# Two dense attentions with their TensorE work regrouped in pairs, and the norm ahead of the first of them moved into the feed-forward stage before it

**Trace summary.** The page is one execution under the profiler, slowest core; times in us unless marked ns, Lnnn a source line. Parts: engine busy times, 40 slices in busy tenths (PEclk is TensorE's granted clock), DMA queues, the critical chain, the costliest instruction groups (busy, mean ns, idle before and its releaser), DMA issues. The chain is left out here.

```text
span 1553.8 us, 27460 instructions
## 1 busy us (share of the span) xinstructions
PE 1350.4 (87%) x9166; PEld 1004.6 (65%) x9166; DVE 987.2 (64%) x3022; ACT 884.2 (57%) x2570; POOL 488.4 (31%) x856
## 2 busy tenths in 40 slices
PE   2599999999999895896789999798799898899889
PEld 1488888889889783695444444486455675445467
DVE  4699999999999514435468996323257345777241
ACT  2288888888888601421457778441675423557631
POOL 3244444444444122344330000344012341123343
PEclk9799999999999997997969999998899798789899
DMA  4010010010000002100000000001100100000000
GB/s 172 4 32 16 16 30 15 15 30 15 15 31 2 1 0 86 69 0 7 1 1 2 2 2 2 1 1 40 58 1 2 41 1 7 2 2 3 2 1 28
DMA packets 20355, 29.51 MB, mean 19 GB/s; under 512 B 3984, under 2 KB 17056, under 8 KB 19872
## 3 DMA queue, kind: packets, MB, share of 16 engines
q1 hardware_dynamic: 20256, 28.23, 5.6%
HBM read 26.91 MB, written 1.05 MB: 18 GB/s over the span
## 5 line engine op out<-in xcount | busy, mean ns | idle before, releaser
L2108 ACT ACTIVATE arena<-ps 128x512 f32<-128x512 f32 (+3 forms) x384 | 184.4, 582 | 57.6 <-PE ps L1842 57.3
L1961 DVE TENSOR_REDUCE btlow<-ps 128x1 f32<-128x512 f32 x256 | 159.4, 684 | 43.8 <-PE ps L1833 43.7
L753 ACT ACTIVATE h_probs<-h_probs,h_recip 128x256 f32<-128x256 f32 (+1 forms) x256 | 107.8, 468 | 36.8 <-DVE h_recip L632 33.0
L683 POOL TENSOR_TENSOR xn<-xn,h_cross 128x128 f32<-128x128 f32 x128 | 65.5, 511 | 196.9 <-DVE h_cross L615 196.9
L613 DVE SCALAR_TENSOR_TENSOR xn<-h_qkv,h_rs,arena 128x128 f32<-128x128 f32 x256 | 107.9, 422 | 2.3 <-POOL h_rs L690 2.3
L690 POOL TENSOR_TENSOR h_rs<-h_ms,a_power 128x2 f32<-128x2 f32 x128 | 90.7, 709 | 10.0
L538 PE MATMUL ps<-ident,h_probs 128*128 128x128 f32 x432 | 72.4, 283 | 19.1 <-ACT h_probs L753 18.2
L1833 PE MATMUL ps<-btst 48*128 48x512 f32 x256 | 82.2, 465 | 3.0 <-ACT btst L2071 0.8
L519 PE MATMUL ps<-a_wh,xl 128*128 128x384 f32 x256 | 83.4, 407 | 0.9 <-PEq L285 0.9
L744 ACT ACTIVATE xn<-h_qkv 128x128 f32<-128x128 f32 x256 | 78.7, 324 | 4.6 <-DVE h_qkv L604 4.6
L727 ACT ACTIVATE h_probs<-ps,h_negmax 128x256 f32<-128x256 f32 (+1 forms) x128 | 58.9, 460 | 34.1 <-DVE xn L645 33.4
(11 more groups left out here) (412 smaller groups left out, 3642.3 us busy)
## 6 DMA issues: line engine op xcount, KB each, us to landing
a_w<-in_wqkv SPq DMA_DIRECT2D x16, 384.0 KB, 3.1
a_bias<-in_bqkv SPq DMA_DIRECT2D x16, 192.0 KB, 3.3
a_wo<-in_wo SPq DMA_DIRECT2D x1, 2048.0 KB, 11.8
f_raw<-in_w_gu SPq DMA_DIRECT2D x4, 512.0 KB, 9.9
i_gu<-in_wq_gu SPq DMA_DIRECT2D x1, 1408.0 KB, 6.1
arena<-in_b_win SPq DMA_DIRECT2D x1, 1280.0 KB, 6.5
x<-in_x SPq DMA_DIRECT2D x1, 1024.0 KB, 5.3
a_mask<-in_mask_a SPq DMA_DIRECT2D x1, 1024.0 KB, 8.7
```

Source lines behind the costliest of these rows:

```text
L753: ins = nc.scalar.activation(probs[:, m % 2, c0:c1], probs[:, m % 2, c0:c1], ACT.Copy, scale=recip[:, m % 2, j:j + 1])
L1961: nc.vector.tensor_reduce(tops[:, h, t, c:c + 1], scores, AX.X, ALU.max).then_inc(piece_read, 1)
L2108: nc.scalar.activation(probs[b % PROBS][:, e, c0:BANK], ps[:, bank_of("st", i), c0:BANK], ACT.Exp, scale=float(DH) ** -0.5).then_inc(exp_r ...
```

**Starting point.**

| what | value |
|---|---|
| median of 3 runs | 1554.23 us (1553.11 to 1555.49) |
| the profiled execution, its own time | 1555.36 us |
| its span in the profile | 1553.8 us |
| busy share of the span | TensorE 87%, VectorE 64%, ScalarE 57%, GpSimd 31% |
| mean granted clock of TensorE | 0.926 of full speed |
| attention b, granted clock in 720-740, 740-760, 760-780, 780-800, 800-840 us | 0.68, 0.83, 1.00, 0.77, 0.73 |
| attention b, steps, 840 to 960 us: busy of 120 us | TensorE 117.48, VectorE 108.68, ScalarE 92.48, clock 1.00 |
| attention c, first part, 1280 to 1320 and 1320 to 1360 us, granted clock | 0.83, 0.79 |
| attention c, 1365 to 1460 us: idle of VectorE before its maxima | 14.3 + 2.5 us |

**Reference program.**

```python
# x: (1, 1024, 256) float32; 16 heads of 16
x = x + sparse_and_local(layernorm(x))
x = x + hadamard_ffn(layernorm(x))            # 256 -> 1024 -> 256
x = x + L0_attn_b(layernorm(x))
x = x + hadamard_ffn(layernorm(x))
x = x + lightning_attn(layernorm(x))
x = x + int8_ffn(layernorm(x))                # 256 -> 704 -> 256
x = x + L1_attn_b(layernorm(x))
x = x + int8_ffn(layernorm(x))

def L0_attn_b(X):
    Xn = layernorm(X) * ln_w + ln_b
    Q, K, V = split(Xn @ W_in)
    Q, K = rope(Q), rope(K)
    probs = softmax(Q @ K.T / sqrt(16))
    return (probs @ V) @ W_out + X

def L1_attn_b(x):
    q, k, v = split(x @ W_in + b_in)
    scores = where(causal, -inf, q @ k.T) / sqrt(16)
    return (softmax(scores) @ v) @ W_out + b_out
```

**Patch.** It has five parts and an order.

1. Pieces, and transposed scores, are issued in pairs: both banks are claimed first, and then both matmuls are issued.
2. The first four projections come ahead of all stacks; the two halves of the values are computed behind the first two stacks, in banks of their own; the late projections are whole and placed after pieces 3, 7, 15 and 35, the stacks after pieces 13, 19 and 27, and the last one goes to steps 1 and 2.
3. In attention b, too, VectorE places pairs 1 and 3 of each early stack, and ScalarE pairs 0 and 2.
4. After piece 35 one matmul into bank 7 whose result nobody reads follows each pair, and four follow the last pair.
5. The second norm ahead of attention b becomes a second `TileNorm` in f1, tile by tile, and VectorE instead of GpSimd adds the epsilon in every `TileNorm`.

Within a step the order on TensorE, and in the ring, was: transposed, pieces, transposed, pieces. It becomes: pieces, transposed, pieces, transposed.

```diff
+        dve.wait_ge(self.aggr_ready, t + 1)
+        self.nc.vector.tensor_scalar(self.rs[:, t:t + 1], self.mv[:, t, 1:2], EPS_LN, None, ALU.add).then_inc(self.var_ready, 1)
 
     def pool_rstd(self, pool, t):
 
         rs = self.rs[:, t:t + 1]
-        pool.wait_ge(self.aggr_ready, t + 1)
-        self.nc.gpsimd.tensor_scalar(rs, self.mv[:, t, 1:2], EPS_LN, 1.0, ALU.add, ALU.mult).then_inc(self.var_ready, 1)
         pool.wait_ge(self.var_ready, t + 1)
...
-    def vector_norm(self, dve, t):
+    def vector_norm(self, dve, t, free=None):
         dve.wait_ge(self.rstd_ready, t + 1)
+        if free is not None:
+            dve.wait_ge(free, t + 1)
         self.nc.vector.tensor_scalar(self.nat[:, t, :], self.x[:, t, :], self.mv[:, t, 0:1], self.rs[:, t:t + 1],
                                      ALU.subtract, ALU.mult).then_inc(self.norm_ready, 1)
 
     def pool_also(self, pool, t):
         if self.also:
             pool.wait_ge(self.norm_ready, t + 1)
-            self.nc.gpsimd.tensor_tensor(self.x[:, t, :], self.x[:, t, :], self.nat[:, t, :], ALU.add)
+            self.nc.gpsimd.tensor_tensor(self.x[:, t, :], self.x[:, t, :], self.nat[:, t, :], ALU.add).then_inc(self.also_added, 1)
 
...
                     norm.vector_norm(dve, n - 2)
-                if norm and n >= 3:
+                if second and 0 <= n - 2 < T:
+                    second.vector_stats(dve, n - 2, norm.norm_ready)
+                if norm and 0 <= n - 3 < T:
                     norm.vector_low(dve, n - 3)
+                if second and 0 <= n - 3 < T:
+                    second.vector_norm(dve, n - 3, norm.also_added)
+                if second and n >= 4:
+                    second.vector_low(dve, n - 4)
 
...
                     norm.pool_also(pool, n - 2)
+                if second and n >= 2:
+                    second.pool_rstd(pool, n - 2)
...
-    PROJECT_AT = {0: (4, 0), 1: (4, 1), 4: (5, 0), 5: (5, 1), 10: (6, 0), 11: (6, 1), 14: (7, 0), 15: (7, 1)}
-    VALUES_AT = {2: (0, 0), 3: (0, 1), 8: (1, 0), 9: (1, 1)}
-    SELECT_AT = {6: (4, 0), 7: (4, 1), 12: (5, 0), 13: (5, 1), 18: (6, 0), 19: (6, 1)}
-    SELECT_IN = {2: (7, 0), 3: (7, 1)}
+    PROJECT_AFTER = {3: 4, 7: 5, 15: 6}
+    STACK_AFTER = {13: 4, 19: 5, 27: 6}
+    STACK_IN = {1: (7, 0), 2: (7, 1)}
+    TURN_AFTER, LAST_PROJECT = 33, 35
 
 
     def placed_by(i, pair):
 
-        if causal and i < SOON and pair % 2:
+        if i < SOON and pair % 2:
             return placed_too, i * PAIRS // 2 + pair // 2 + 1
-        return placed, (i * PAIRS // 2 + pair // 2 + 1 if causal and i < SOON else
-                        i * PAIRS + pair + 1 - (SOON * PAIRS // 2 if causal else 0))
+        return placed, i * PAIRS // 2 + pair // 2 + 1 if i < SOON else i * PAIRS + pair + 1 - SOON * PAIRS // 2
 
     PARTS = [(g, n) for g in range(H // GROUP) for n in ((1, 0) if causal else (0, 1))]
     NU = len(PARTS)
...
     def on_diagonal(n, j):
         return causal and j >= PER * n
 
...
-    for i in range(SOON + 1):
-        if i < SOON:
-            project_takes(i)
-        if i >= 1:
-            for pair in range(PAIRS):
-                takes(("select", (i - 1) * PAIRS + pair), pair)
+    for i in range(SOON):
+        project_takes(i)
+    for i in range(SOON):
+        for pair in range(PAIRS):
+            takes(("select", i * PAIRS + pair), pair)
+        if i < 2:
+            takes(("values", i), PROJ + 2 * i, PROJ + 2 * i + 1)
     early = 0
     for e in range(DUE[0]):
         takes(("piece", e), early % EARLY_RING)
...
         if e == TURN_AFTER:
             takes(("x", 0), early % EARLY_RING)
             early += 1
-        at = slot_of(e)
-        if at in PROJECT_AT and PROJECT_AT[at][1] == 0:
-            project_takes(PROJECT_AT[at][0])
-        if at in VALUES_AT and VALUES_AT[at][1] == 0:
-            takes(("values", VALUES_AT[at][0]), PROJ, PROJ + 1)
-        if at in SELECT_AT:
-            i, part = SELECT_AT[at]
-            for pair in (2 * part, 2 * part + 1):
-                takes(("select", i * PAIRS + pair), 6 + pair % 2)
+        if e in STACK_AFTER:
+            for pair in range(PAIRS):
+                takes(("select", STACK_AFTER[e] * PAIRS + pair), 6 + pair % 2)
+        if e in PROJECT_AFTER:
+            project_takes(PROJECT_AFTER[e])
+        if e == LAST_PROJECT:
+            project_takes(7)
     takes(("out", 0), OUT)
     taken = 0
     for b in range(len(ALL) + 2):
         ring = []
         if b < len(ALL):
-            ring += [("st", b * GROUP), ("st", b * GROUP + 1), *(("piece", e) for e in first_pieces(b)),
-                     ("st", b * GROUP + 2), ("st", b * GROUP + 3), *(("piece", e) for e in other_pieces(b))]
-        if b in SELECT_IN:
-            i, part = SELECT_IN[b]
+            ring += [*(("piece", e) for e in first_pieces(b)), ("st", b * GROUP), ("st", b * GROUP + 1),
+                     *(("piece", e) for e in other_pieces(b)), ("st", b * GROUP + 2), ("st", b * GROUP + 3)]
+        if b in STACK_IN:
+            i, part = STACK_IN[b]
             ring += [("select", i * PAIRS + 2 * part), ("select", i * PAIRS + 2 * part + 1)]
...
+            value_bias(0)
+            value_bias(1)
             late_unit(4)
-            value_bias(0)
             late_unit(5)
-            value_bias(1)
...
-            def piece(e):
-                h, t, c, wide = PIECES[e]
-                bank = claim("piece", e)
+            def piece(*both):
+
+                for e in both:
+                    claim("piece", e)
+                e = both[0]
+                h = PIECES[e][0]
                 if e == 0 or PIECES[e - 1][0] // 2 != h // 2:
                     pe.wait_ge(*placed_by(h // 8 * SOON + SOON - 1, h // 2 % PAIRS))
+                for e in both:
+                    one_piece(e)
+
+            def one_piece(e):
+                h, t, c, wide = PIECES[e]
+                bank = bank_of("piece", e)
                 nc.tensor.matmul(ps[:, bank, 0:wide], st[rows(h, ROWS), h // 2, 0, t * P:(t + 1) * P],
                                  st[rows(h, ROWS), h // 2, 1, c * BANK:c * BANK + wide],
                                  start=True, stop=True).then_inc(piece_done, 1)
 
-            def transposed(b, e):
-
+            def transposed(b, *both):
+
+                for e in both:
+                    claim("st", b * GROUP + e)
+                for e in both:
+                    one_transposed(b, e)
+
+            def one_transposed(b, e):
                 u, n, j, c0 = ALL[b]
                 h = PARTS[u][0] * GROUP + e
-                bank = claim("st", b * GROUP + e)
+                bank = bank_of("st", b * GROUP + e)
                 nc.tensor.matmul(ps[:, bank, c0:BANK], st[rows(h, ROWS + 2), h // 2, 1, j * P:(j + 1) * P],
                                  st[rows(h, ROWS + 2), h // 2, 0, n * BANK + c0:(n + 1) * BANK],
                                  start=True, stop=True).then_inc(st_done, 1)
...
                                           start=True, stop=True)
                 mm.then_inc(m_turned, 1)
 
-            for i in range(SOON + 1):
-                if i < SOON:
-                    project(i, 0)
-                    project(i, 1)
-                if i >= 1:
-                    stack(i - 1, range(PAIRS))
-            for e in range(DUE[0]):
-                piece(e)
+            def keep_warm(times):
+
+                for _ in range(times):
+                    nc.tensor.matmul(ps[:, OUT, 0:D], ident[:], xp[0][:, 0, 0:D].bitcast(F32), start=True, stop=True)
+
+            for i in range(SOON):
+                project(i, 0)
+                project(i, 1)
+            for i in range(SOON):
+                stack(i, range(PAIRS))
+                if i < 2:
+                    values(i, 0)
+                    values(i, 1)
+            for e in range(0, DUE[0], 2):
+                piece(e, e + 1)
+                e += 1
                 if e == TURN_AFTER:
                     maxima(0)
-                at = slot_of(e)
-                if at in PROJECT_AT:
-                    project(*PROJECT_AT[at])
-                if at in VALUES_AT:
-                    values(*VALUES_AT[at])
-                if at in SELECT_AT:
-                    i, part = SELECT_AT[at]
-                    stack(i, (2 * part, 2 * part + 1))
-            claim("out", 0)
+                if e in STACK_AFTER:
+                    stack(STACK_AFTER[e], (0, 1))
+                    stack(STACK_AFTER[e], (2, 3))
+                if e in PROJECT_AFTER:
+                    project(PROJECT_AFTER[e], 0)
+                    project(PROJECT_AFTER[e], 1)
+                if e == LAST_PROJECT:
+                    project(7, 0)
+                    project(7, 1)
+                    claim("out", 0)
+                if e > LAST_PROJECT:
+                    keep_warm(1)
+            keep_warm(4)
             for b in range(len(ALL) + 2):
                 if b < len(ALL):
                     if b in FIRST_STEP:
```

(57 more changed lines are left out.)

**After the run.** Change in run time: +2.1%.

The changed kernel took 1585.62 us, the median of 4 runs (1582.94 to 1595.07), beside 1554.86 us for the kernel before on the same chip. The ratio is 1.021, with a 95% interval of 1.0166 to 1.0255: it is slower by about 31 us, where a gain of 35 us was forecast. In the kernel after, L1850 are the pieces, L1865 the transposed scores and L1944 the products with the values. All times are medians over executions in the undisturbed state of the chip; one execution of one experiment, 1881.81 us at a granted clock of 0.76, is left out for that reason. Both profiled executions can be cut at the same events: the first projection of an attention, its first piece, its first transposed scores, and its last ones.

The account below looks back on a forecast made before the run. Where the change acts, it took single engines to be held by the order of the others' work. Minus 6, 12, 4, 8 and 6, plus 1, sum to 35 us: 1554 becomes about 1519; predicted 1520 us, range 1504 to 1537.

Parts of the forecast that it names:

- The norm: Between the separate norm's first statistics and the first projection: 11.4 us, of which only the last tile's chain stays, minus 6.
- 1 us against it: Feed-forward loop: double norm work makes VectorE the limit by a little, plus 1 us.
- The first part of attention b: Early pieces of b: VectorE's 44 maxima wait 23.3 us for their matmuls; the new placing takes away half, minus 12.
- Attention c: All of attention c: same parts as b, smaller matmuls and an order on VectorE that changes less, minus 6 us.
- The first steps of b and the clock: Start of b's steps: no longer slow, partly because the added matmuls keep TensorE's clock up, minus 4 us.
- The steps: Steps of b: pieces first gives a loop of about 2.3 us, VectorE's 2.48 us becomes the limit, minus 8.
- The other side that was named: Steps: TensorE's clock falls, some 20 take 5.2 us instead of 2.5, plus 54, about 1573 us; chance of slower 0.04.

**Why the prediction was wrong.**

The forecast was 1520 us, the kernel took 1585.62 us beside 1554.86 us before. The main cause of the loss is the new arrangement ahead of the steps: with the first parts of both attentions put back alone, the kernel took 1559.77 us, 26 us less. In each attention there are two stretches ahead of the steps: from the first projection to the first piece, and from there to the first transposed scores. The four grew by 27.9 us in the profile, 19.0 us of it ahead of the first pieces, where the values and all projections now stand in line.

**The norm: right.** 6 us were forecast for taking the second norm into the feed-forward stage, and 1 us against it. The first projection of attention b started 5.4 us sooner, and with the norm's part alone the kernel took 1550.97 us beside 1554.73, 3.8 us less.

**The first part of attention b: wrong in its sign.** The forecast was minus 12 us; the two stretches grew by 10.3 us. The step that failed took the 23.3 us in which VectorE waited for early matmuls as time to be had, half of it by moving other work out of between. The waits came to 21.8 us. That other work, the two halves of the values, filled gaps: VectorE has about 28 us of work in a stretch of 47 us, and the late units pass through three other engines meanwhile. With it gone the stretch became no shorter, 50.9 us for 46.6. Ahead of the first piece, where nothing runs beside it, the same work is in line: in attention c the first half waits for its bank (2.84 us), then runs (4.5 us), and holds up the next stack, so that the first stacks came 8.1 and 7.8 us apart instead of 3. Two single edits give the sizes. With only the values moved behind the first pieces, these came 5.2 us sooner in b and 9.9 us in c. With only the projections put ahead of the stacks in the old first part, they came 1.7 and 3.1 us later. That is 6.9 and 13.0 us, beside the 6.0 and 13.0 us by which these stretches grew.

Behind the first pieces the values were not free as whole blocks: moved there, they made the stretches 5.4 and 5.1 us longer, and the kernel gained nothing. In halves at their old slots they seem to be free. Two kernels with the late work in halves, one with the values in their old slots and one with the values ahead, took 26.6 and 33.8 us to the first piece in b, 18.8 and 30.2 us in c, and the stretch behind was no shorter without the values (49.8 and 49.9, 39.2 and 44.3 us). They differ in the added matmuls and the early claims as well, of which each alone left these stretches as they were, and in b in VectorE's placing, which no run tests alone. The changed kernel with nothing but the values back in their old slots was not run.

**Attention c: wrong in its sign.** It was priced by analogy at minus 6 us, with no row of its first part, and its first part and steps took 25.0 us more. VectorE had already placed half of the stacks there, so only what costs was new to it: its first piece came 13.0 us later, the largest item of all.

**The first steps of b and the clock: right in size, the cause shown in part.** 4 us were forecast, partly by the added matmuls. The steps of b take 183.1 us with them and 187.2 without, at a granted clock of 0.99 and 0.95. TensorE's clock has two levels, 1.2 and 2.4 GHz. Before the change the first 21.2 us of the steps stood at 0.50, the lower level; in the changed kernel they had 0.92, and without the added matmuls 0.55. The added matmuls are not all of it: with them and the old order of a step the same time had 0.63, and without them, with the old first part but the projections ahead of the stacks, 0.83. The Trainium skill's "TensorE: Matmul & The Clock Gate", Part 1, says that activity releases the throttle; these steps agree. But the early pieces issued twice left the clock in their stretch where it was (0.75 for 0.73 in b, 0.65 for 0.68 in c), and the stretches grew by 3.3 and 5.5 us: there added activity did not help.

**The steps: the mechanism right, a size off.** The forecast said that with the pieces first the last transposed matmul of a step would wait for a maximum of the same step instead of the last piece for an exponential. It does. The loop was put at 2.3 us, below VectorE's 2.48 us, so VectorE was to be the limit. It measured 2.80 us: first piece to its maximum 0.54 us, the maximum 0.62 us, from its end to the held pair 0.22 us, from there to the products 0.43 us, the products to the next piece 0.99 us. The old loop, through an exponential, had 2.66 us. The claim in pairs was not priced at all: with it, and with the old order, a step takes 2.76 us, since both pieces of a pair wait for what only the second needed. Pairs and order together cost 8.8 us (1559.77 us with them and the old first part, 1550.97 us without), where a gain of 8 us in b alone was forecast. Most of it lies in b. In c the clock hides the price: with the old order put back in the changed kernel the steps of c took 124.4 us instead of 134.0, but at a granted clock of 0.95 for 0.86. With the new order they took 128.5 us at 0.90 and 137.7 us at 0.81, and a straight line through the eight kernels that have it gives about 123 us at 0.95, an estimate. So nothing is left there for the order.

**The other side that was named did not come.** It was a clock that falls in the steps, for plus 54 us. In b it rose from 0.94 to 0.99; in c it fell from 0.90 to 0.86, and all of c's steps took 7.4 us more.

**What stays open.** The clock between the first piece and the first transposed scores is 0.73 and 0.68, before 0.87 and 0.82. Whether this is a cause of the 8.9 us there or comes from TensorE's waits is not settled: no single edit to the changed kernel lifted it above 0.76, and the old first part brought it back to 0.86 and 0.81. But the clock moves by itself as well: in c the kernel before had 37.8 us at 0.82, and with the norm's part alone, which leaves this stretch as it was, 41.0 us at 0.72. What a step order or a first part costs is also partly returned by the clock of what follows: the projections ahead made the first parts 7.8 us longer and the kernel no slower, as the steps then ran 7.3 us faster. And the parts do not add up one by one: the values put elsewhere as blocks, and the late work in halves with the values ahead, each gained nothing, though the whole first part put back gained 26 us.

**What to carry to other kernels.**

Work of a busy engine that stands between the items of a slower chain may be free in small portions, though the slower engine shows waits: before moving it, ask what else ends those waits, and what runs beside it at the new place. A matmul that claims two buffers at once waits for the later, and in a loop of buffers shorter than a step the order decides which engine's latency is in the loop; add up that loop with start-to-start times from the trace, not with the engines' busy times. Price each instance of a shared routine from its own rows.

**What the runs showed of the hardware.**

A pair of matmuls of 48 to 50 rows on different halves of the rows takes the time of one: 0.24 us from pair to pair at full clock with 512 columns each (884.85 to 885.09 us). Two matmuls of 128 rows and 512 columns, at full clock too, take 0.47 us, 0.24 us each (1298.73 to 1299.20 us, after):

```profile
1298.73 0.63 PE L1804 MATMUL ps<-xl,c_wh 128*128 128x512 f32 x2
1299.20 0.63 PE L1804 MATMUL ps<-xh,c_wh 128*128 128x512 f32 x2
```

The Trainium skill's "TensorE: Matmul & The Clock Gate", Part 3, states that matmuls on distinct row groups run concurrently; this trace agrees. The pair was as fast before the change, when each bank was claimed on its own, so the claims in pairs had nothing to win here.

The same instruction stream ahead of the first piece of c had a granted clock of 0.77 in one profiled execution and 0.73 in others, and with it 28.7 or 30.1 us. Behind the first piece of c the same stream had 0.82 or 0.72, and 37.8 or 41.0 us. Differences of a microsecond or two between stretches of single profiles mean little here.
